# Causal attention worked in pairs of heads on the two row halves of TensorE

### What is the reference?

```python
q3 = (x @ wq).reshape(b, t, h, 3).transpose(0, 2, 1, 3)      # t = 512, h = 16
k3 = (x @ wk).reshape(b, t, h, 3).transpose(0, 2, 1, 3)
v = (x @ wv).reshape(b, t, h, hd).transpose(0, 2, 1, 3)      # hd = 8
scores = einsum('bhtd,bhsd->bhts', q3, k3) * scale
scores = scores + q_on_dir[..., :, None] * k_on_dir[..., None, :]
scores = jnp.where(causal, scores, -jnp.inf)
out = einsum('bhts,bhsd->bhtd', softmax(scores), v)
x = x + out.transpose(0, 2, 1, 3).reshape(b, t, c) @ wo
```

### What does the change do?

Heads go in pairs: the even one has its operands on rows 0 to 63 of the array, the odd one on rows 64 to 127, in different banks. The first products come in three fills of two banks for a pair; the mask is added by two half-height products for each tile and head; a reduction takes the maxima of both heads at once. The second products have two banks instead of three, and five exponentials for a pair instead of four. The value products are done in two halves of a group. One set of keys is held instead of two, and zeroing of the operands goes away. The third bf16 part is made on GpSimd instead of VectorE, and the four value projections of a batch are taken from the bank at once. The order of odd jobs is new.

```diff
-            def first(b, h, par):
...
-                def tile(bank, c0, i, start, stop):
-                    nc.tensor.matmul(PS[:, bank, c0:c0 + (i + 1) * P], q[:, i * P:(i + 1) * P], kk[:, 0:(i + 1) * P],
-                                     start=start, stop=False, skip_group_check=True)
-                    return nc.tensor.matmul(PS[:, bank, c0 + i * P:c0 + (i + 1) * P], ident_bf[:, :], mask_ts[:, :],
-                                            start=False, stop=stop, skip_group_check=True)
...
+            def fill(b, p, i, par):
+
+                if i == 0 and p % (PAIRS // 2) == 0:
+                    pe.wait_ge(qk_loaded[p // (PAIRS // 2)], b * 64 + 64)
+                n = b * FILLS + 3 * p + i
+                if not (isinstance(b, int) and b == 0 and p == 0 and i < 2):
+                    pe.wait_ge(max_done, n - 1)
+                buf = S1 + 2 * ((3 * p + i) % 2)
+                tiles = (((3, 0),), ((2, 0),), ((1, 0), (0, 3 * P)))[i]
+                for at, (t, c0) in enumerate(tiles):
+                    for e in range(2):
+                        rows = slice(e * GR, e * GR + ROWS)
+                        nc.tensor.matmul(PS[:, buf + e, c0:c0 + (t + 1) * P], q[rows, par, p, t * P:(t + 1) * P],
+                                         k[rows, par, p, 0:(t + 1) * P], start=(at == 0), stop=False,
+                                         skip_group_check=True)
+                for t, c0 in tiles:
+                    for a in range(2):
+                        for e in range(2):
+                            rows = slice(e * GR, (e + 1) * GR)
+                            last = nc.tensor.matmul(PS[:, buf + e, c0 + t * P:c0 + (t + 1) * P], pick[rows, a, :],
+                                                    mask_ts[rows, a, :], start=False, stop=(a == 1),
+                                                    skip_group_check=True)
+                last.then_inc(in_first, 1)
+
+            def second(b, p, i, par):
...
+                n = b * SECONDS + 6 * p + i
+                if not (isinstance(b, int) and b == 0 and p == 0 and i < 2):
+                    pe.wait_ge(exp_done, n - 1)
+                e = i % 2
+                rows = slice(e * GR, e * GR + SHIFTED)
+                for at, (j, c0) in enumerate((((0, 0),), ((1, 0), (3, 3 * P)), ((2, 0),))[i // 2]):
+                    last = nc.tensor.matmul(PS[:, S2 + e, c0:c0 + S - j * P], k[rows, par, p, j * P:(j + 1) * P],
+                                            q[rows, par, p, j * P:S], start=(at == 0), stop=True,
+                                            skip_group_check=True)
+                last.then_inc(in_second, 1)
...
+                for j in ((1, 2) if late else (0, 3)):
+                    for g in range(NG):
+                        h = gr * NG + g
+                        last = nc.tensor.matmul(PS[g * VW:(g + 1) * VW, OUTB, j * P:S], v[:, par, j, h, :],
...
+                for p in range(PAIRS):
+                    here = 0 <= kind < B
+                    if kind + 1 < B:
+                        fill(n + 1, p, 2, nxt)
+                    if here:
+                        second(n, p, 0, par)
+                        second(n, p, 1, par)
+                    ahead(p, 0)
+                    if here:
+                        second(n, p, 2, par)
+                        second(n, p, 3, par)
+                    ahead(p, 1)
+                    if here:
+                        second(n, p, 4, par)
+                        second(n, p, 5, par)
+                    name, m = use_at(n, kind, p, 0)
+                    if name:
                         run_use(name, batch_of(name, n), m)
-                        m = m + 1
+                    if p >= 2 and here:
+                        out_part(n, p // 2 - 1, p % 2, par)
...
+            def largest(b, p, i):
+                dve.wait_ge(in_first, b * FILLS + 3 * p + i + 1)
+                buf = S1 + 2 * ((3 * p + i) % 2)
+                hf, hh = p // (PAIRS // 2), 2 * p % HALF
+                for t, c0 in (((3, 0),), ((2, 0),), ((1, 0), (0, 3 * P)))[i]:
+                    last = nc.vector.tensor_reduce(nmax[:, hf, t, hh:hh + 2], PS[:, buf:buf + 2, c0:c0 + (t + 1) * P],
+                                                   AX.X, ALU.max, negate=True)
+                last.then_inc(max_done, 1)
...
+            def exps(b, p):
...
+                for i in range(4):
+                    lo = BANK * (i // 2)
+                    act.wait_ge(in_second, n + i + 1)
+                    nc.scalar.activation(ex[:, e + i % 2, lo:lo + BANK], PS[:, S2 + i % 2, :],
+                                         ACT.Exp).then_inc(exp_done, 1)
+                act.wait_ge(in_second, n + 6)
+                nc.scalar.activation(ex[:, e:e + 2, 2 * BANK:EX], PS[:, S2:S2 + 2, 0:EX - 2 * BANK],
+                                     ACT.Exp).then_inc(exp_done, 2)
...
+                def ahead(p, i):
+
+                    if p + 1 < PAIRS and kind + 1 < B:
+                        fill(n + 1, p + 1, i, nxt)
+                    elif p + 1 == PAIRS and kind + 2 < B:
+                        fill(n + 2, 0, i, par)
```

More of the change, by code:

```diff
@@ L1110, in phase_geometric_attention, with put @@
     ROWS = len(TERMS) * D
-    GR = 32
-    NG = P // GR
+    SHIFTED = ROWS + 3
+    GR = 64
     HALF = H // 2
-    SL = NG
-    VW = 32
+    PAIRS = H // 2
+    SETS = H // 2
+    NG, VW = 4, 32
+    GROUPS = H // NG
     EX = T * (T + 1) // 2 * P
     NEG = -1e30
-    S1A, S1B, S1C, S2A, OUTB, MISC = 0, 1, 2, 3, 6, 7
+    S1, S2, OUTB, MISC = 0, 4, 6, 7
+    FILLS, SECONDS = 3 * PAIRS, 6 * PAIRS
     BF16 = mybir.dt.bfloat16
     def plan(n):
[L1124 to L1128, removed]
+        us = [[] for _ in range(2 * PAIRS)]
+        def put(p, late, name):
+            us[2 * p + late].append(name)
         if 0 <= n < B:
-            put(c1=0, back0=10, back1=14)
+            put(0, 1, "c1")
+            put(4, 0, "back0")
+            put(6, 0, "back1")
         if 1 <= n <= B:
-            put(back2=1, back3=5, turn=6, out=7)
+            put(0, 0, "back2")
+            put(2, 0, "back3")
+            put(3, 1, "turn")
+            put(5, 1, "out")
         if n + 1 < B:
-            put(c0=9)
+            put(4, 1, "c0")
         if n + 2 < B:
-            put(xnT=2, proj=3, v0=11, v1=12, v2=13, v3=15)
+            put(1, 1, "xnT")
+            put(2, 1, "proj")
+            put(3, 0, "v")
         return us
-    START = ["xnT", "proj", "v0", "v1", "v2", "v3"]
+    START = ["xnT", "proj", "v"]
     def n_uses(n):
-        return sum(len(u) for u in plan(n).values())
-    def place_of(k, name):
-        return [u for us in plan(k).values() for u in us].index(name)
+        return sum(len(u) for u in plan(n))
     def misc_base(n, k):
@@ L1152, in misc_base, with use_at, use_of @@
         return (n - 1) * n_uses(1) + misc_base(1, 1)
+    def use_at(n, k, p, late):
+        us = plan(k)
+        if not us[2 * p + late]:
+            return None, 0
+        return us[2 * p + late][0], misc_base(n, k) + sum(len(u) for u in us[:2 * p + late])
+    def use_of(n, k, name):
+        order = [u for us in plan(k) for u in us]
+        return misc_base(n, k) + order.index(name)
     with ExitStack() as ctx:
@@ L1235, in write_stack @@
                 sp.wait_ge(stack_written, b * (2 * len(TERMS) * 16) + 2 * len(TERMS) * 16).then_inc(stack_passed, 1)
[L1237 to L1243, removed]
             def load_qk(b, par, hf):
                 if not (isinstance(b, int) and b < 2):
-                    sp.wait_ge(in_second, (b - 2) * (2 * H) + (hf + 1) * H)
-                s0, s1 = hf * SL // 2, (hf + 1) * SL // 2
-                for g in range(NG):
+                    sp.wait_ge(in_second, (b - 2) * SECONDS + (hf + 1) * (SECONDS // 2))
+                s0, s1 = hf * SETS // 2, (hf + 1) * SETS // 2
+                for g in range(2):
                     rows = slice(g * GR, g * GR + ROWS)
[L1252 to L1255, removed]
+                    for a, dst in enumerate((q, k)):
+                        sp.dma_start(dst[rows, par, s0:s1, :],
+                                     stack[b, a, 2 * s0 + g:2 * s1:2].rearrange("s r n -> r s n")
+                                     ).then_inc(qk_loaded[hf], 16)
             def move_c(b, par, hf):
@@ L1262, in move_c @@
                 sp.wait_ge(c_written, b * 32 + (hf + 1) * 16)
-                for g in range(NG):
-                    sp.dma_start(qx[g * GR + ROWS:g * GR + ROWS + 3, par, hf * HALF + g:(hf + 1) * HALF:NG, :],
-                                 shifts[b, hf, :, g:HALF:NG, :]).then_inc(c_loaded[hf], 16)
+                for g in range(2):
+                    sp.dma_start(q[g * GR + ROWS:g * GR + SHIFTED, par, hf * SETS // 2:(hf + 1) * SETS // 2, :],
+                                 shifts[b, hf, :, g:HALF:2, :]).then_inc(c_loaded[hf], 16)
             for dst, src in ((wq3[:, :, :], Wq.rearrange("c (h d) -> c h d", d=3)),
@@ L1274, in _, with step @@
```

(231 more changed lines are left out.)

176 lines of the change are left out of this document (59 added, 117 removed).

### Where does the old version spend its time?

How to read it: one execution, slowest core, us unless ns; L and a number is a source line. 1 busy time by engine, 2 the same in 40 slices (tenths; PEclk the granted TensorE clock), 3 DMA queues, 4 the chain that set the end, 5 groups by cost and what they waited for, 6 DMA issues and landing times. The chain is left out here.

```text
span 2553.8 us, 43849 instructions
## 1 busy us (share of the span) xinstructions
PE 2215.7 (87%) x13121; PEld 1126.4 (44%) x13121; DVE 1927.2 (75%) x3685; ACT 1455.3 (57%) x3027; POOL 1359.5 (53%) x1250
## 2 busy tenths in 40 slices
PE   5778787689999999999999999947999999999848
PEld 2444444234444444444444444423555555555334
DVE  4888788487887787787877877757888888878373
ACT  3444443266676666666666666612666666666521
POOL 6899997365555566655556665122444444444320
PEclk8898899599999999999999999968999999999969
DMA  3000000000000000000000000002111111111062
GB/s 78 1 0 0 0 0 1 14 1 1 0 0 0 0 0 0 0 0 0 0 0 0 0 0 1 1 16 61 56 49 49 55 43 58 40 58 41 4 247 83
DMA packets 69160, 61.11 MB, mean 24 GB/s; under 512 B 10305, under 2 KB 60609, under 8 KB 69089
## 3 DMA queue, kind: packets, MB, share of 16 engines
q1 hardware_dynamic: 67936, 59.43, 7.5%
q10 hardware_dynamic: 1152, 0.79, 0.2%
HBM read 42.62 MB, written 17.56 MB: 24 GB/s over the span
## 5 line engine op out<-in xcount | busy, mean ns | idle before, releaser
L678 POOL TENSOR_TENSOR b_vprod<-b_xvg,b_wv 128x2560 f32<-128x2560 f32 x62 | 277.8, 4481 | 453.5 <-DVE b_wv L933 451.0
L725 ACT ACTIVATE b_probT<-banks 128x512 f32<-128x512 f32 x512 | 306.1, 598 | 324.0 <-PE banks L814 323.6
L1571 DVE TENSOR_REDUCE c_nmax<-banks 128x1 f32<-128x512 f32 (+3 forms) x1024 | 426.4, 479 | 75.1 <-PE banks L1459 72.9
L904 DVE TENSOR_REDUCE b_nmax<-banks 128x2 f32<-128x1024 f32 x256 | 312.2, 1220 | 192.1 <-PE banks L804 186.9
L714 ACT ACTIVATE b_prob<-banks,b_nmax 128x512 f32<-128x512 f32 x512 | 352.6, 689 | 18.6 <-DVE b_nmax L904 17.6
L814 PEld LDWEIGHTS banks<-ident,b_prob 128*128 128x128 f32 x2048 | 229.5, 141 | 263.2 <-issue 187.6
L814 PE MATMUL banks<-ident,b_prob 128*128 128x128 f32 x2048 | 313.4, 280 | 7.1 <-ACT b_prob L714 2.6
L1330 POOL TENSOR_SCALAR_AFFINE_SELECT c_ex<-c_ex 128x384 f32<-128x384 f32 x256 | 133.6, 522 | 331.9 <-ACT c_ex L1379 331.1
L825 PE MATMUL banks<-b_probT,b_v 128*64 128x512 f32 x1024 | 277.3, 620 | 30.6 <-issue 21.8
L804 PE MATMUL banks<-b_k,b_q 64*128 64x512 f32 x1024 | 292.2, 648 | 3.5 <-ACT b_prob L714 2.8
L1377 ACT ACTIVATE c_ex<-banks 128x512 f32<-128x512 f32 x256 | 152.9, 597 | 180.7 <-PE banks L1480 177.3
(11 more groups left out here) (233 smaller groups left out, 4046.9 us busy)
## 6 DMA issues: line engine op xcount, KB each, us to landing
d_w<-in_L_ffn_w SPq DMA_DIRECT2D x16, 1024.0 KB, 14.4
c_stack<-c_parts SPq DMA_DIRECT2D x192, 64.0 KB, 1.9
c_k<-c_stack SPq DMA_DIRECT2D x64, 96.0 KB
c_qx<-c_stack SPq DMA_DIRECT2D x128, 48.0 KB
c_k<-c_stack SPq DMA_DIRECT2D x128, 48.0 KB
x<-in_L_attn_x SPq DMA_DIRECT2D x16, 256.0 KB, 2.8
out<-x SPq DMA_DIRECT2D x16, 256.0 KB, 3.2
c_qx<-c_shifts SPq DMA_DIRECT2D x128, 6.0 KB
```

The lines of the kernel that those rows point to most:

```text
L678: own.only(nc.gpsimd.tensor_tensor(vprod[:, :, :, :], xvg[:, i, 0:VC].rearrange("p (a e k) -> p a e k", a=1, e=E).to_broadcast([P, H, E, DH]),
L725: nc.scalar.activation(probT[:, hh, i, :], PS[:, TURN + hh, :], ACT.Copy).then_inc(turned_taken, 1)
L904: nc.vector.tensor_reduce(nmax[:, pr % 2, i, :], PS[:, 2 * (i % 2):2 * (i % 2) + 2, :], AX.X, ALU.max, negate=True).then_inc(max_ready, 1)
L1571: nc.vector.tensor_reduce(nmax[:, hf, i, hh:hh + 1], PS[:, bank, c0:c0 + (i + 1) * P], AX.X, ALU.max, negate=True).then_inc(max_done, 1)
```

### How long did it take before?

| in 200 us | busy, us | instructions |
|---|---|---|
| TensorE, products | 196.62 | 1781 |
| VectorE | 163.92 | 435 |
| ScalarE | 131.67 | 223 |
| GpSimd | 82.64 | 183 |

### What did the forecast say?

TensorE's in-order stream was taken as tightest in the third phase: 5.0 us a pair, 0.2 less, saves 24 us over 120 pairs; the first step's 5 us and less zeroing make about 30, giving 2530 us, range 2475 to 2575.

### Faster or slower?

The edit cost 10.3% of the run time.

The changed kernel takes 2820.31 us (median of four runs, 2812.63 to 2833.72) against 2558.76 us for the kernel before, beside it on the chip. The ratio is 1.1029, with a 95% interval of 1.0985 to 1.1074: about 10% slower.

A forecast was written before the change was run, and what follows sets the result against it.

The forecast's parts named there:

- The step that failed: Third phase, TensorE: costs priced at about 0.43 ns a column; value products about 1.07 us a pair and odd jobs 0.8 stay.
- The overlap: Third phase, TensorE: two products on row halves overlap, so first and second products cost 0.55 us each a pair, not 1.1.
- The chain: Third phase, a pair: 2.7 us to the sixth second product's issue, 1.9 value products and odd jobs, 0.4 third fill; 5.0 us.
- the 5.19: Third phase before the change: TensorE's time for two heads, from 77 heads in 200 us; a pair was to take 0.2 less.
- The rival: Third phase: longer reductions also hold up the next fills in TensorE's order; a pair takes 5.5 us, kernel 2590 us; slower 0.21.
- The saving: Third phase, TensorE: first and second products of a pair cost 0.55 us each instead of 1.1 by overlapping on row halves.

### Why was the prediction wrong?

**Main cause.** The prediction was 2530 us, a little faster; the kernel took 2820.31 us. The change is slow because its first and second products use 24 and 27 rows of TensorE's array instead of 128, and with that the granted clock fell from 1.00 to between 0.69 and 0.76 in the third phase. Shown from both sides: the kernel before with nothing changed but its products cut to those rows went from 2555 to 3196 us, with clock 0.50 to 0.59; the changed kernel with these products put back on 128 zero-padded rows went from 2820 to 2670 us, with clock 0.98 to 1.00, although it lost the overlap. A third run shows that the lost or kept overlap does not decide it: with the products of both heads on the even head's rows they go one after the other too, but on 24 and 27 rows, and the kernel took 2908.73 us with clock 0.69 to 0.72. (In the kernel before cut to few rows, about a third of the added time is not the clock but changes between products of few and of many rows, about 0.1 us each, an estimate.)

**It isn't the waits in TensorE's stream.** The changed kernel on 128 rows leaves TensorE without a product for as long as the changed kernel does (busy for 186.28 and 187.63 us between 2000 and 2200 us), and its clock there is 0.98 against 0.72. Extra products put into the waits, about 0.9 us a pair, left the clock at 0.84 on 24 rows and brought it to 0.96 on 128 rows. The stream with those on 24 rows was no thinner: its pairs at a granted clock of 0.97 or more are the shorter ones, 5.7 us (48 pairs) against 6.1 us (106 pairs) on average, and shorter at each of the eight places in a batch. Nor is it the alternation of few and many rows, which costs about 0.1 us at each change: the extra products of 128 rows add to it, and the clock rose. The Trainium skill, page "TensorE: Matmul & The Clock Gate", section "What's actually happening", says that the gate goes by how busy TensorE has been. If busy means time at work, these runs do not agree, nor does the kernel before cut to few rows, whose TensorE shows as busy for 200.00 of 200 us at a clock of 0.59; the measurement decides.

**The step that failed.** The prediction took every cost from rows at the full clock, 0.43 ns a column and 1.07 us of value products a pair, and let these "stay". They didn't: the same 16 value products took 1.28 us at the full clock and 2.36 us at the lower one (1.07 is too little even at the full clock, since the row that it came from had 0.64 us for eight). Narrowing products was treated as free, and the zeros in the other rows as waste. They were what kept the clock at 2.4 GHz.

**The overlap was right.** The prediction expected two heads on two row halves to run beside each other, as two 64-row products do in the second phase. They do: two 27-row products of 512 columns took 0.39 us together, and one on 128 rows takes 0.39 in the kernel before. The Trainium skill, page "TensorEngine Tiling (Array Packing)", section "Theoretical Speedup", gives up to 2x for a contraction of 64 or less; for the products alone the trace agrees, and the kernel still lost 10%.

**The chain was right in kind and too short in size.** The prediction added up 5.0 us a pair: 2.7 from the first second product (the ones for the exponentials) to the issue of the sixth, 1.9 for value products and odd jobs, and 0.4 for the third fill of first products and masks. The trace of the changed kernel has the 2.7: from 1808.09 us to about 1810.8, which is the end of the last two products (1811.07) less the 0.27 us of one at the full clock. The third fill takes 0.60 us (1807.49 to 1808.09), not 0.4. The sum went by columns alone, and in the trace a change between the 24- or 27-row products and the 64-row masks costs about 0.1 us more: two 24-row products of 512 columns hold the stream for 0.31 us (1808.32 to 1808.63), where one of 128 rows held it for 0.23 in the kernel before, and the masks of a pair take about 0.75 us (0.2, 0.2 and 0.32) where the sum had 0.43. The twelve pairs of the changed kernel at a granted clock of 0.97 or more average 5.5 us, so value products and odd jobs come to 2.2 us. Two heads took 5.05 before, over the whole phase; the 5.19 that the prediction compared with came from one stretch. So even at the full clock the change would have been slower, by 0.4 to 0.5 us a pair, some 57 us in 127 pairs; of the 257 us by which the third phase grew, the other 200 or so are the clock. This split is an estimate: few pairs ran at the full clock, and not all places in a batch are among them.

**The rival had the right side and the wrong reason.** The prediction's rival, a slower kernel at 2590 us, named a pair of 5.5 us because the longer reductions would hold up the fills. The length is right at the full clock, but TensorE's weight loads waited only 9.1 us for maxima between 1850 and 2400 us, against 73.7 us for exponentials. VectorE is idle more than before: it is busy for 104.33 of 200 us, before for 163.92.

**Left open.** Where the remaining 115 us of the changed kernel on 128 rows lie in detail was not tried. Its pairs take 747.3 us together, against 641.7 before, so 106 lie there. A part is a wait at the turn of the loop, every second batch: at its five turns the pairs hold 2.5 to 4.0 us without a product, 14 us in all, where no head of the kernel before has more than 0.68 us; that run's timeline:

```profile
2204.53 0.82 PE L1471 MATMUL banks<-c_k,c_q 128*128 128x256 bf16 x4 [3.79 <-issue]
```

Another part is the six changes a pair between 128-row products and 64-row masks, by the 0.1 us above at most 0.6 us a pair, and the order, with the products that no longer overlap. How much each of these costs, and why the wait at the turn is there, no run shows.

### What carries over to other kernels?

Before products are made narrower in rows, look at the granted clock of the stretch: here it was 1.00 with the zero rows in place and fell without them. The saving was, by the prediction's sum, about 1.1 us of TensorE's time a pair; at the lower clock the value products alone, which were not touched, lost that much (1.28 to 2.36 us). Price a change of TensorE's work at both clock levels, and treat a forecast that rests on rows of the full clock as holding only while the shape of the products stays. Count, too, how often the stream changes between products of few and of many rows. When a clock falls, one run that changes only the rows, in the old order, tells it from a longer chain, if its pairs at the full clock are read beside it.

### What did the runs show of the hardware that was not expected?

- The kernel before with its products on 24 and 27 rows had a granted clock of 0.50 to 0.59 with TensorE shown as busy in all of the 200 us, against 1.00 with the same products on 128 rows, most of them zeros; the whole kernel took 25% longer, about two thirds of that (an estimate) by the clock.
- Extra products of about 0.9 us a pair, put into the same waits of the changed kernel, gave a clock of 0.84 (24 rows) and 0.96 (128 rows).
- Rows made no difference to the length of a single product at the full clock: 0.39 us for 512 columns on 24 rows and on 128, and 0.39 us for two of them on both halves.
- A change between products of 24 rows and of 128 rows cost about 0.1 us of TensorE's stream: the next product started 0.32 us after a 512-column product instead of 0.23, and a head took 3.4 us at the full clock instead of 2.5.
